# Attention stage in tiles of 128 channels instead of 96, written out without a loop

**Trace summary.** The page is one execution under the profiler, slowest core; times in us unless marked ns, Lnnn a source line. Parts: engine busy times, 40 slices in busy tenths (PEclk is TensorE's granted clock), DMA queues, the critical chain, the costliest instruction groups (busy, mean ns, idle before and its releaser), DMA issues. The chain is left out here.

```text
span 6620.3 us, 86309 instructions
## 1 busy us (share of the span) xinstructions
PE 5274.0 (80%) x24064; PEld 4119.1 (62%) x24064; DVE 4838.0 (73%) x6656; ACT 4134.9 (62%) x7702; POOL 3923.0 (59%) x3244
## 2 busy tenths in 40 slices
PE   5969999588466666666666666558879999999999
PEld 5969999477233333333333333347768888888888
DVE  4437777899499988889999988878845555555555
ACT  0036666366578787777877877745545656565565
POOL 0049999355387777777777777635534444444444
PEclk9989999899778877787888888689989999999999
DMA  6977777588301121122221122168842222223230
GB/s 182 264 173 198 195 195 186 146 265 247 63 15 44 44 44 44 44 52 51 55 49 44 44 44 44 30 183 252 230 109 67 66 67 61 70 60 73 54 79 24
DMA packets 387677, 688.84 MB, mean 104 GB/s; under 512 B 20131, under 2 KB 345990, under 8 KB 367942
## 3 DMA queue, kind: packets, MB, share of 16 engines
q1 hardware_dynamic: 332932, 528.89, 33.9%
q10 hardware_dynamic: 54386, 156.21, 6.6%
HBM read 451.38 MB, written 233.67 MB: 103 GB/s over the span
## 5 line engine op out<-in xcount | busy, mean ns | idle before, releaser
L1059 PE MATMUL proj_ps<-mixT,kvr_weights 96*96 96x448 f32 x2688 | 1179.5, 588 | 567.3 <-ACT k_all L1126 516.6
L1584 POOL TENSOR_TENSOR hidden_part<-hidden_whole,hidden_part 128x448 fp32r<-128x448 f32 x672 | 752.2, 1158 | 1024.8 <-ACT hidden_part L1549 1024.8
L1059 PEld LDWEIGHTS proj_ps<-mixT,kvr_weights 96*96 96x96 f32 x2688 | 453.3, 176 | 1201.3 <-ACT k_all L1126 612.7
L1243 POOL TENSOR_TENSOR input_times_v<-input_factor,v_all 96x448 f32<-96x448 f32 x448 | 557.5, 1244 | 440.6 <-ACT input_factor L1136 410.8
L657 POOL TENSOR_TENSOR omni_in_part<-omni_norm,omni_in_part 118x448 fp32r<-118x448 f32 x384 | 469.4, 1224 | 530.0 <-ACT omni_in_part L719 511.6
L1453 PE MATMUL f_out_ps<-hidden_part,ffn_wv_parts 128*128 128x448 f32 (+1 forms) x3360 | 722.0, 370 | 0.7 <-POOL hidden_part L1584 0.7
L414 POOL TENSOR_TENSOR dw_band_part<-dw_band,dw_band_part 112x862 fp32r<-112x862 f32 x192 | 438.0, 2281 | 466.4 <-ACT dw_band_part L525 466.1
L1453 PEld LDWEIGHTS f_out_ps<-hidden_part,ffn_wv_parts 128*128 128x128 f32 (+1 forms) x3360 | 578.1, 177 | 104.9 <-POOL hidden_part L1584 35.4
L87 PE MATMUL omni_ps<-omni_in_part,omni_band_part 118*118 118x432 f32 (+1 forms) x1152 | 435.4, 378 | 237.9 <-DVE omni_band_part L689 226.7
L1627 DVE TENSOR_SCALAR hidden_whole<-f_hid_ps 128x448 f32<-128x448 f32 x672 | 417.4, 622 | 250.6 <-POOL hidden_part L1584 156.7
L1073 PE MATMUL out_ps<-attention_out_weights,gated_wkv 96*112 96x192 f32 x1792 | 414.1, 399 | 177.6 <-DVE residual_pairs L1342 135.2
(11 more groups left out here) (176 smaller groups left out, 13901.3 us busy)
## 6 DMA issues: line engine op xcount, KB each, us to landing
dw_band<-flat SPq DMA_DIRECT2D x48, 1508.5 KB
xin<-x SPq DMA_DIRECT2D x16, 2352.0 KB, 13.2
x_pointwise<-xp ACTq DMA_DIRECT2D x16, 2352.0 KB, 18.9
dw_in<-x_pointwise SPq DMA_DIRECT2D x24, 1568.0 KB
y_gelu<-dw_out ACTq DMA_DIRECT2D x48, 784.0 KB
omni_in<-y_gelu SPq DMA_DIRECT2D x48, 784.0 KB
att_mix<-omni_out ACTq DMA_DIRECT2D x48, 784.0 KB
mix_pairs<-att_mix SPq DMA_DIRECT2D x32, 1176.0 KB
```

The lines of the kernel that those rows point to most:

```text
L1059: mm = pe.matmul(projected_bank(r.ct, t, o)[0:CT, 0:TC], keep.wkvr[:, k, o, r.ct * CT:(r.ct + 1) * CT], xT[:, k, t * TC:(t + 1) * TC], sta ...
L1243: pool.tensor_tensor(grid(EV[unit.slot % 2]), grid(E[unit.slot]), part_of(vS, unit), ALU.mult).then_inc(ev_done, 1)
L1584: pool.tensor_tensor(rounded(kk[n % 2][1][:, h, :]), whole[h % KW][:, :], kk[n % 2][0][:, h, :], ALU.subtract).then_inc(kl_ready, 1)
```

**Starting point.**

| what | value |
|---|---|
| median time of three executions | 6589.09 us |
| profiled execution: its time, its span | 6622.14 us, 6620.3 us |
| busy share of the span: PE, DVE, ACT, POOL | 80%, 73%, 62%, 59% |
| 3200 to 3400 us (attention), busy us of 200: DVE, POOL, ACT, PE | 186.72, 163.18, 156.44, 134.58 |
| granted TensorE clock there | 0.80 |
| 2800 to 3800 us: units of work (multiply-adds of line 1323) | 175 |
| 2800 to 3800 us: VectorE idle put down to issue, before the first running maximum of an image's units (L1299) | 41.7 us |
| store of one image, x_pointwise, 2352 KB, issue to landing | 18.9 us |
| load of one image, xin, 2352 KB, issue to landing | 13.2 us |

**Computes.**

```python
k = xs2 @ att_wk.T; v = xs2 @ att_wv.T; sr = sigmoid(xs2 @ att_wr.T)
def step(carry, kv_t):                  # per image and channel, over T = 3136 pixels
    p, q, o = carry; kt, vt = kv_t
    no = maximum(o, u + kt); A = exp(o - no); Bc = exp(u + kt - no)
    y = (A * p + Bc * vt) / (A * q + Bc)
    no2 = maximum(w + o, kt); A2 = exp(w + o - no2); B2 = exp(kt - no2)
    return (A2 * p + B2 * vt, A2 * q + B2, no2), y
v = _wkv(sp_decay[0] / T, sp_first[0] / T, k, v)         # pixels in row order
v2 = _wkv(sp_decay[1] / T, sp_first[1] / T, k2, v2)      # pixels in column order
tok = tok + gamma1 * (sr * v @ att_wo.T)
xf = _ln(tok, ln2_g, ln2_b)             # needs the sum and the sum of squares over channels
```

**Change tried.** Two images now make three tiles of 128 channels: the first 128 channels of image 0, the last 64 channels of both images together, the first 128 channels of image 1. This gives 24 tiles. The weights are laid out for that on the host; the middle tile takes three matmuls for each of k, v and r, the others two. All supersteps are written out, with plain numbers as semaphore targets. The mix is loaded in two parts; the separate tile for the gated result is gone, since the gate writes into r. The residual is added for two row pairs in one instruction, and the channel sum comes as a 193rd column: the output weights have a column of their row sums, and the residual has the sums of y, which the normalization before it now stores.

```diff
-            def project(r, t):
-                    for k in range(KT):
-                        mm = pe.matmul(projected_bank(r.ct, t, o)[0:CT, 0:TC], keep.wkvr[:, k, o, r.ct * CT:(r.ct + 1) * CT],
-                                       xT[:, k, t * TC:(t + 1) * TC], start=(k == 0), stop=(k == KT - 1))
+            def project(step, t):
+                pair, kind = divmod(step, 3)
+                low = [x_low[:, low_slot(2 * pair + n, t), :] for n in range(2)]
+                for o in range(3):
...
+                    if kind == 1:
+                        for n in range(2):
+                            pe.matmul(to[n * END:(n + 1) * END, 0:TC], keep.w_low[:, o, LOW:C], low[n],
+                                      start=True, stop=False)
                     else:
+                        pe.matmul(to[:, 0:TC], keep.w_low[:, o, 0:LOW], low[kind // 2], start=True, stop=False)
+                    part = (0, 2, 1)[kind]
+                    pe.matmul(to[:, 0:TC], keep.w_end[:, o, part * 128:(part + 1) * 128], x_end[:, t, :],
+                              start=False, stop=True).then_inc(bank_ready, 1)
...
             def add_residual(image, group):
                 if group == 0:
-                    dve.wait_ge(y_loaded, image.at(16, 16))
-                for j in range(JC * group, JC * (group + 1)):
-                    q = j % 2
-                    if q == 0:
-                        dve.wait_ge(out_ps_ready, image.at(PJ // 2, j // 2 + 1))
-                    dve.scalar_tensor_tensor(Y[:, :, j], o_ps[(j // 2) % 2][0:PXC, q * C:(q + 1) * C], 1.0,
-                                             Y[:, :, j], ALU.mult, ALU.add, accum_out=s1[:, j:j + 1]
-                                             ).then_inc(tok_done, 1)
+                    dve.wait_ge(y_loaded, 32 * (image + 1))
+                for jp in (2 * group, 2 * group + 1):
+                    dve.wait_ge(out_ps_ready, image * (PJ // 2) + jp + 1)
+                    y = Y[:, :, 2 * jp:2 * jp + 2]
+                    dve.tensor_tensor(y, o_ps[jp % 2][0:PXC, 0:2 * CY].rearrange("p (q c) -> p c q", q=2), y, ALU.add
+                                      ).then_inc(tok_done, 1)
...
-        def supersteps(eng, step):
-
-            step(0, 0)
-            step(0, 1)
-            with eng.Fori(0, B - 1) as i:
-                step(i, 2)
-                step(i, 3, done=Image(i))
-            step(B - 1, 2)
...
+        def finished(step):
+
+            pair, kind = divmod(step - 3, 3)
+            return 2 * pair + kind if step >= 3 and kind < 2 else None
...
+            def store(image):
+                sp.wait_ge(sq_done, PJ * (image + 1))
+                sp.dma_start(groups(tok_d, image, 0, NG), in_groups(Y[:, 0:C, :], NG)).then_inc(stored, 16)
+                for d, t in ((s1_d, Y[:, C, :]), (s2_d, s2[:, :])):
+                    sp.dma_start(dram(d, image * PJ, [[B * PJ, PXC], [1, PJ]]), t).then_inc(stored, 16)
+                sp.wait_ge(stored, 48 * (image + 1))
+                if image + 1 < B:
+                    load_y(image + 1)
```

More of the change, by code:

```diff
@@ L765, in _ @@
                 copy_pairs(sp, s2[:, :], s2_d, loaded)
+            if kept_d is not None:
+                copy_pairs(sp, kept_d, s1[:, :], kept)
             sp.wait_ge(step, 5)
@@ L901, in need @@
         def need(eng, sem, value):
-            if not isinstance(value, int) or value > 0:
+            if value > 0:
                 eng.wait_ge(sem, value)
-        def at_superstep(i, m_, of):
-            return isinstance(i, int) and (i, m_) == of
-        FIRST, SECOND, LAST = (0, 0), (0, 1), (B - 1, 2)
         columns_at = [p for p in range(UNITS) if p not in ROWS_AT]
         class Unit:
[L916 to L924, removed]
-            def count(self, before=0):
-                return self.i * (2 * UNITS) + (self.m * UNITS + self.position + 1 - before)
@@ L930, in units_of @@
[L930 to L945, removed]
@@ new lines, in count @@
+            def count(self, before=0):
+                return self.n + 1 - before
+        steps, line = [], []
+        for step in range(TILES + 1):
+            if step == 0:
+                places = [(True, q, NQ + q) for q in range(NQ)]
+            elif step == TILES:
+                places = [(False, q, q) for q in range(NQ)]
+            else:
+                places = [(True, ROWS_AT.index(p), p) if p in ROWS_AT else (False, columns_at.index(p), p)
+                          for p in range(UNITS)]
+            steps.append([Unit(len(line) + a, step, *place) for a, place in enumerate(places)])
+            line += steps[-1]
@@ new lines, in attention, with near, turns @@
+        unit_of = {(unit.tile, unit.rows, unit.q): unit for unit in line}
+        def near(unit, distance):
+            n = unit.n + distance
+            return line[n] if 0 <= n < len(line) else None
+        def turns(step):
+            return (2, 1, 0)[step % 3]
+        entry = {}
+        for step in range(TILES):
+            for t in range(-2, NCH):
+                if t >= 0:
+                    for o in range(3):
+                        entry["project", step, t, o] = len(entry)
+                if t + 2 < NCH:
+                    for half in range(turns(step)):
+                        entry["turn", step, t + 2, half] = len(entry)
@@ L975, in _ @@
         def _(sp):
[L976 to L987, removed]
@@ L1022, in attention, with groups, in_groups, load_low @@
-        assert (PER_IMAGE + UC * NCH) % 2 == 0
+            row = B * G * PJ
+            LG, EG = LOW // G, END // G
+            def groups(t, b, first, count):
+                return dram(t, b * G * PJ + first * PXC * row, [[row, PXC], [PXC * row, count], [1, G * PJ]])
+            def in_groups(t, count):
+                return t.rearrange("p (g c) j -> p g (c j)", g=count)
+            def load_low(image):
+                sp.dma_start(in_groups(X0[:, :, :], LG), groups(mix_d, image, 0, LG)).then_inc(x_loaded, 16)
@@ new lines, in load_ends, with load_y @@
+            def load_ends(pair):
+                for n in range(2):
+                    sp.dma_start(in_groups(X2[:, n * END:(n + 1) * END, :], EG), groups(mix_d, 2 * pair + n, LG, EG)
+                                 ).then_inc(ends_loaded, 16)
+            def load_y(image):
+                sp.dma_start(in_groups(Y[:, 0:C, :], NG), groups(y_d, image, 0, NG)).then_inc(y_loaded, 16)
+                sp.dma_start(Y[:, C, :], dram(sy_d, image * PJ, [[B * PJ, PXC], [1, PJ]])).then_inc(y_loaded, 16)
@@ new lines, in _ @@
+            load_ends(0)
+            load_y(0)
+            for step in range(TILES + 2):
+                pair, kind = divmod(step, 3)
+                if step < TILES and kind < 2 and 2 * pair + kind + 1 < B:
+                    sp.wait_ge(bank_ready, entry["turn", step, NCH - 1, turns(step) - 1] + 1)
+                    load_low(2 * pair + kind + 1)
+                    if kind == 0 and 2 * pair + 2 < B:
+                        load_ends(pair + 1)
+                if finished(step) is not None:
+                    store(finished(step))
@@ new lines, in project @@
+            def project(step, t):
+                pair, kind = divmod(step, 3)
+                low = [x_low[:, low_slot(2 * pair + n, t), :] for n in range(2)]
+                for o in range(3):
+                    e = entry["project", step, t, o]
+                    need(pe, bank_read, e - 1)
+                    to = bank(e)
+                    if kind == 1:
+                        for n in range(2):
+                            pe.matmul(to[n * END:(n + 1) * END, 0:TC], keep.w_low[:, o, LOW:C], low[n],
+                                      start=True, stop=False)
+                    else:
+                        pe.matmul(to[:, 0:TC], keep.w_low[:, o, 0:LOW], low[kind // 2], start=True, stop=False)
+                    part = (0, 2, 1)[kind]
+                    pe.matmul(to[:, 0:TC], keep.w_end[:, o, part * 128:(part + 1) * 128], x_end[:, t, :],
+                              start=False, stop=True).then_inc(bank_ready, 1)
@@ L1063, in project_out @@
             def project_out(image, group):
+                pair, n = divmod(image, 2)
+                att = [rS[:, tile % 4, :] for tile in (3 * pair + 2 * n, 3 * pair + 1)]
                 if group == 0:
-                    pe.wait_ge(g_done, image.at(2, 3))
+                    pe.wait_ge(g_done, 3 * pair + 2 + n)
                 for jp in (2 * group, 2 * group + 1):
-                    pe.wait_ge(tok_done, image.at(PJ, 2 * jp + 1))
+                    need(pe, tok_done, image * (PJ // 2) + jp - 1)
@@ L1070, in project_out @@
                     for q in range(2):
                         j = 2 * jp + q
-                        for ct in range(KT):
-                            mm = pe.matmul(o_ps[jp % 2][0:PXC, q * C:(q + 1) * C],
-                                           att[:, ct, PXC * j:PXC * (j + 1)],
```

(169 more changed lines are left out.)

366 lines of the change are left out of this document (166 added, 200 removed).

**Outcome.** The kernel now needs 8.9% less time.

The kernel after took 6011.38 us (median of four runs, 5986.09 to 6021.96) against 6595.79 us for the kernel before (median of four runs). The ratio is 0.9106, with a 95% interval of 0.9071 to 0.9140; by the medians it is 584 us less. The prediction was 5,985 us, in a range of 5,880 to 6,100.

The account below looks back on a forecast made before the run. VectorE was taken to set the pace: 336 units at 5.55 us make 1,865 us, plus 75 us for filling, draining and residual loads, a stage of 1,940 us, 600 us less; forecast 5,985 us, range 5,880 to 6,100.

Parts of the forecast that it names:

- an instruction's duration goes with its pixels and not its partitions: VectorE's scans on the sums: a 128-channel unit priced like a 96-channel one, so 448 units become 336.
- The forecast time per unit: Scans on the sums: 5.55 us per unit on average, 1,865 us for 336 units.
- the middle tile's extra matmuls: TensorE, middle tile: 63 matmuls take 49 us, 73 with output projection, of some 75 us; ScalarE waits for banks.
- the squares come closer together: ScalarE: 448 row pairs squared as before within fewer units, rising to about 4.7 us busy per unit.
- The cheaper residual addition: VectorE's residual: 448 additions of 0.51 us replaced by 224 of twice the size at 0.56 us.
- gaps priced as the loop's: VectorE's idle time named issue, put down to the loop's turn: some 130 us in all would go.
- Filling, draining and reloads: Ends of the stage and residual loads: 75 us added on top of the 336 units.
- The reload of the residual: Store (18.9 us) and next residual load (13.2 us) must fit six units; about 5 us may be lost eight times.
- a stage of 1,940 us: The whole stage of scans on the sums: 1,940 us forecast, 600 us less than before.
- the way to the other side: Middle tile and residual reload stall in-order ScalarE: 7.6 us per unit, 6,630 us total; chance of slower 0.03.

**Why the prediction was right.**

**The main cause.** Nearly the whole gain comes from packing the same scans into 24 tiles of 128 channels instead of 32 of 96. A unit is the work on 448 pixels of one tile, and a superstep is 14 units. With the loop written out and nothing else changed, the kernel took 0.9977 of the time before; with the tiles too, and the residual still added one row pair at a time, 0.9089, which is 586 us less; the full change took 0.9106. The prediction said that an instruction's duration goes with its pixels and not its partitions, so that 448 units become 336. That was right: a scan took 1147 ns on 128 partitions against 1137 on 96. The units took nearly as long as before (5.74 us against 5.65), and a quarter of them is gone: the stage fell from 2529 to 1929 us.

**The forecast time per unit was 0.2 us too low.** The prediction had 5.55 us per unit; three supersteps in a row, which bring in the three tiles of two images, took 242.25 us for 42 units, which is 5.77. It was forecast by kind of superstep: 5.0 us per unit in the one where no image is finished, 5.6 in the first of the two that project an image out and add its residual, 6.0 in the second, which brings in the middle tile. Measured: 4.90, 6.20 and 6.20. The first kind is where it missed most. The prediction put the longer supersteps down to TensorE and the middle tile's extra matmuls, but the two kinds are equally long (86.77 and 86.87 us), and both fall, by 9.5 and 8.7 us on average, when ScalarE's squares are left out, with TensorE's work unchanged. ScalarE does wait for the projections' banks as forecast, but hardly more in the middle tile (7.9 us) than in the first kind (6.7) and in the third (5.5); TensorE was busy for 65 us there and not 73. Of ScalarE the prediction said that the squares come closer together, and it priced them as busy time only. That price was right: 4.74 us per unit, where 4.7 was forecast. But ScalarE works in order, and up to eight squares in a row (0.73 us each) stand ahead of the copy of k that VectorE waits for. The packing did not take that away: a superstep with a residual was longer than one without by 19.0 us on average before (89.1 and 70.1), by 15.1 with the loop alone written out (85.8 and 70.6) and by 18.4 after (86.9 and 68.5). Whether the amount of the squares or their place in ScalarE's order counts for more was not tried; that ScalarE is busy for only 73.8 of 86.8 us there speaks for the place, which is an argument and no proof.

**The cheaper residual addition gave nothing.** The prediction counted 448 additions of 0.51 us against 224 of 0.56 in VectorE's sum. The price was right (545 ns), and VectorE's busy time fell by 4.9 us in each superstep with a residual. But going back to single additions left the supersteps at 86.74 and 86.89 us against 86.77 and 86.87. Where the gain went is shown too, into waits for ScalarE: with the single additions VectorE's waits before its running maxima, from 1870 to 3610 us, fell from 202 to 140 us. With ScalarE's squares left out, the single additions do cost: 5889.06 us against 5854.84, 34 us.

**Most of the gaps priced as the loop's were not the loop's.** The prediction took the idle time of VectorE named issue for a cost of the loop's turn and expected 130 us to go. Its main row, 41.7 us per 1000 us before a running maximum, comes to 105 us over the stage; with the 12.4 us per 1000 us named issue before a scan on the sums it would be 137. With the loop written out alone the kernel gained 14 us (4 to 26), and the gaps before the running maximum stayed: 96.3 us in 30 times, against 95.6 in 30 before. They end 0.04 to 0.05 us after ScalarE's copy of k. That they come once per superstep, 13 times in 1000 us, and not once per turn of two supersteps, could be read before the change. The 12.4 us did belong to the loop: these gaps are gone without it, and so are gaps of 2.9 us of ScalarE that the prediction did not count.

**Filling, draining and reloads did not come on top.** The prediction added 75 us for them. 336 units at that pace would be 1938 us, and the stretch from the first scan to the last gate took 1929. Its first 22 units took 127.3 us, 5.79 each, so filling cost next to nothing over the average pace. Of the 16 images only 14 are finished beside 14 units, one beside the last seven units and one after the last gate, so the stretch carries less of the residual than the average does. The reload of the residual, feared at 5 us eight times, is on time between the gates, where VectorE has no wait for a DMA; one of them was issued at 2507.4 us, landed after 12 to 13 us, and the first addition began at 2525.4 with no wait for it. It does cost once, at the very end, as the waits from 3655 to 3720 us show.

```profile
DVE residual_pairs L1302 <- DMA residual_pairs<-y_sums: 24.6, 1, 24.6
```

The last two images are finished right behind each other there, with no column units in between to hide the load. The kernel before had no such wait: its last image began its residual at 4289.2 us, 3 us after the gate. From the last gate to the last square it took 30.0 us before and 50.8 after.

**The sum.** 0.22 us more per unit over 336 units is 74 us too little, and the 75 us for the ends were nearly all too much. The two errors cancel, which is luck: a stage of 1,940 us was forecast and 1,929 measured to the last gate. The total is 26 us over the forecast. Of these, 14 us are a slip: 2,530 less 1,940 is 590 us and not 600, and 6,589 less 590 is 5,999 and not 5,985. The rest lies within the 21 us more after the last gate and the spread of the runs (5986.09 to 6021.96). The three steps that failed (TensorE as the cause of the long supersteps, VectorE's saving as time, most of the loop's gaps) did not show in the total. The 6,630 us of the way to the other side do not add up either: 336 units of 7.6 us are 2,554 us, which gives 6,613 us without the 75 us for the ends and 6,688 with them; nothing else rests on it.

**What to carry to other kernels.**

When the units of a pipeline cost by pixels and not by channels, filling the partitions removes whole units, and the gain can be estimated as the number of supersteps that fall away, each at its own length: here seven short ones and one long between the first and the last gate. Before counting a saving on the busiest engine, cut the windows at a marker that comes once per superstep and compare kinds of superstep: one kind can be held by another, in-order engine, although the engine with the most busy time is the same in all. A gap named issue is to be checked against what each other engine finishes at that moment, before it is blamed on a loop; and a gap that comes more often than the loop turns is not the loop's.

**What was not expected of the hardware.**

Turning a loop of two supersteps into straight code, on four engines and over 15 turns, gave 14 us in all by the medians (4 to 26), about 1 us per turn of 157 us; in the two profiled executions it was 2.8 us per turn, with 2.9 us of idle ScalarE and 1.7 us of idle VectorE gone at each. A square of 192 elements with its sum on ScalarE has a pace of 0.73 us (2479.53 to 2480.26 us in the kernel after), of which 0.19 us is the record that reads the accumulator; 28 of them come to some 20 us per image, and leaving them out gave back 9 us of each superstep that had them. The mean granted clock of the stage was 0.80 before and 0.86 after, with TensorE busy for 66% and 69% of it (1592.7 of 2417.7 us and 1245.0 of 1801.6 us). A matmul record of the projection was not shorter at the higher clock (584 ns before, 585 to 608 after), though its shape is another: 96 channels by 96 before, 128 by 64 and 128 by 128 after.
